# Expert FFN with gathered tokens: the scatter reads its row numbers from the loaded block instead of from GpSimd's copy

**Profile.** One profiled execution on the slowest core, in us unless ns is written; L12 is line 12 of the kernel. 1 busy time (PEld: TensorE's weight loads), 2 busy tenths in 40 slices (PEclk: granted clock), 3 DMA queues, 4 the chain that ended last, 5 costly groups with the idle time before them and its releaser, 6 DMA issues.

```text
span 467.5 us, 10779 instructions
## 1 busy us (share of the span) xinstructions
PE 297.0 (64%) x2723; PEld 264.8 (57%) x2724; DVE 364.2 (78%) x959; ACT 299.8 (64%) x614; POOL 310.2 (66%) x373
## 2 busy tenths in 40 slices
PE   1458979579114000007999999999999999980000
PEld 0448957567103000005999999999999999970000
DVE  6878989694786870003999999999999999990995
ACT  3678687930026160004999999999999999970763
POOL 2035777777777787750688888888888888884000
PEclk9999998775555555557999999999999999996555
DMA  6995111111111231114133323333233332212999
GB/s 176 252 354 162 51 46 53 51 47 51 61 54 53 73 131 51 51 45 114 36 99 91 95 84 90 93 93 90 81 91 83 98 89 87 64 48 66 368 350 302
DMA packets 54240, 51.14 MB, mean 109 GB/s; under 512 B 7517, under 2 KB 48813, under 8 KB 54214
## 3 DMA queue, kind: packets, MB, share of 16 engines
q1 hardware_dynamic: 45574, 33.98, 24.6%
q0 software_dynamic: 8640, 16.87, 11.0%
HBM read 28.49 MB, written 23.14 MB: 110 GB/s over the span
## 4 chain that ended last, share of the span: by engine, by line
PE 42%; POOL 29%; issue 10%; DMA 6%; DVE 5%; ACT 4%; SPq 2%; POOLq 0%; ACTq 0%; DVEq 0%
POOL pool L474 28%; PE bank L1281 20%; PE bank L1299 13%; PE bank L1304 6%; PE bank L1263 3%; DMA shared<-picked 3%; DVE res L1113 1%; ACT xt L562 1%; DMA pool<-rows,pos 1%; DVE res L1118 1%; DMA res<-in_x_dram 1%; ACT xn_first L579 1%; SPq L431 1%; ACT shared L646 1%; POOL picked L519 1%
## 5 line engine op out<-in xcount | busy, mean ns | idle before, releaser
L474 POOL DMA_INDIRECT pool<-rows,pos x128 | 135.6, 1059 | 63.1 <-issue 36.3
L646 ACT ACTIVATE shared<-bank,b1T,scl 128x256 f32<-128x256 f32 x284 | 136.9, 562 | 52.2 <-PE bank L1281 45.7
L519 POOL DMA_INDIRECT picked<-shared,kept x142 | 139.9, 986 | 43.1 <-issue 32.4
L1299 PE MATMUL bank<-w2p,shared 128*128 x568 | 105.3, 273 | 2.5 <-DVE shared L1050 2.5
L1281 PE MATMUL bank<-shared,w1p 128*128 128x256 f16 x852 | 106.1, 275 | 0.2 <-ACT shared L646 0.2
L1050 DVE SCALAR_TENSOR_TENSOR shared<-shared,scl 128x1024 f16<-128x1024 f32 x71 | 90.7, 1278 | 0.6 <-ACT shared L654 0.5
L1304 PE MATMUL bank<-w2p,shared 128*128 x568 | 89.8, 219 | 0.0
L1281 PEld LDWEIGHTS bank<-shared,w1p 128*128 x852 | 80.8, 98 | 9.5 <-issue 0.6
L1263 PE MATMUL bank<-ident,shared 128*128 128x128 f16 x284 | 28.1, 223 | 52.4 <-DMA shared<-pool 52.4
L1299 PEld LDWEIGHTS bank<-w2p,shared 128*128 128x128 f16 x568 | 55.5, 98 | 8.7 <-issue 3.1
L1304 PEld LDWEIGHTS bank<-w2p,shared 128*128 128x128 f16 x568 | 55.4, 98 | 1.6
(11 more groups left out here) (185 smaller groups left out, 429.2 us busy)
## 6 DMA issues: line engine op xcount, KB each, us to landing
shared<-pool SPq DMA_DIRECT2D x71, 129.0 KB, 2.1
shared<-picked SPq DMA_DIRECT2D x16, 512.0 KB, 6.5
res<-in_x_dram SPq DMA_DIRECT2D x8, 512.0 KB, 5.9
out_dram<-res SPq DMA_DIRECT2D x16, 256.0 KB, 5.7
picked<-shared,kept POOLq DMA_INDIRECT x142
w1f<-in_L_ffn_W_dram SPq DMA_DIRECT2D x1, 2048.0 KB, 10.4
w2f<-in_L_ffn_W_dram SPq DMA_DIRECT2D x4, 512.0 KB, 9.3
pool<-rows,pos POOLq DMA_INDIRECT x128, 2.3
```

The costliest lines, as they stand in the source:

```text
L474: po.indirect_dma_start(pool, bass.IndirectOffsetOnAxis(ap=pos[:, g, b, which:which + 1], axis=0), rows[:, g, b, :], None).then_inc(sent_s ...
L519: po.indirect_dma_start(picked, bass.IndirectOffsetOnAxis(ap=kept[:, n, a:a + 1], axis=0), ob[:, n, a, :], None, bounds_check=2 * N - 1, o ...
L646: ins = act.activation(hf[:, k % 2, c * UNIT:(c + 1) * UNIT], bank[2 * (k % 2) + c // 2][:, (c % 2) * UNIT:(c % 2 + 1) * UNIT], ACT.Gelu, ...
L1299: return pe.matmul(o[:, a * UNIT:(a + 1) * UNIT], hp[:, n % 3, 0, s], w2p[:, bass.ds(w + 2 * c * P, 2 * P)], start=(c == 0 and a == 0), st ...
```

**Starting point.**

| | us |
|---|---|
| median of three runs | 468.35 |
| the profiled execution's own time | 469.25 |
| its span in the trace | 467.5 |
| first and last store of the loop begin | 225.7, 426.9 |
| PE, DVE, ACT, POOL busy | 297.0, 364.2, 299.8, 310.2 |
| POOL: the two stores of a unit, all (L519, x142) | 139.9 |
| POOL: the copy of the numbers, all (L509, x71) | 30.6 |
| granted clock in the loop (240 to 410 us) | 1.00 |

**Task.**

```python
x = x + _L0_gnn_ref(_layernorm(x), adj, ...)       # changes 25 nodes of each batch
xn = _layernorm(x)                                 # and, inside the FFN, a second norm
weights, top_idx = top_k(softmax(xt @ Wr + br), 2) # normalised to sum 1
h = gelu(einsum('end,edh->enh', xn*ln_g + ln_b, W1) + b1)   # E=8, D=128, H=512
y = einsum('enh,ehd->end', h, W2) + b2
x = x + sum(weights * y[chosen experts])
```

**Patch.** The tile `kept`, GpSimd's copy into it and the semaphores `ids_kept` go. The stores read the row numbers in place, in the loaded block. A load into a buffer now waits for the stores of the unit six before, which used it, to have landed; before, it waited for that unit's turning and copy.

```diff
-        kept = sb("kept", [P, NB, HALVES], U32)
+        blk_ids = blk.rearrange("p k (a w) -> p k a w", a=HALVES)[:, :, :, W_ID:W_ID + 1].bitcast(U32)
...
-        ids_kept = [sem(f"ids_kept{k}") for k in range(NB)]
...
-                    sp.wait_ge(blk_T[k], done(k, UNROLL))
-                    sp.wait_ge(ids_kept[k], done(k, UNROLL))
+                    sp.wait_ge(stored[k], done(k, UNROLL, 16 * HALVES))
...
-            def keep(u, k, done):
-
-                po.wait_ge(blk_in[k], done(k, 0, 16))
-                if done(k, UNROLL) is not None:
-
-                    po.wait_ge(stored[k], done(k, UNROLL, 16 * HALVES))
-                po.sem_inc(going, 1)
-                po.tensor_copy(kept[:, k, :], blk[:, k, :].rearrange("p (a w) -> p a w", a=HALVES)[:, :, W_ID].bitcast(U32)
-                               ).then_inc(ids_kept[k], 1)
-
             def store(k, lag, done):
 
                 n = slot(k, lag)
                 po.wait_ge(evacuated[n], done(k, lag))
-                po.wait_ge(ids_kept[n], done(k, lag))
+                po.wait_ge(blk_in[n], done(k, lag, 16))
                 po.sem_inc(going, 1)
                 for a in range(HALVES):
-                    po.indirect_dma_start(picked, bass.IndirectOffsetOnAxis(ap=kept[:, n, a:a + 1], axis=0),
+                    po.indirect_dma_start(picked, bass.IndirectOffsetOnAxis(ap=blk_ids[:, n, a, :], axis=0),
                                           ob[:, n, a, :], None, bounds_check=2 * N - 1,
                                           oob_is_err=False).then_inc(stored[n], 16)
 
             def units(u, k, done):
-                keep(u, k, done)
                 if done(k, 3) is not None:
                     store(k, 3, done)
```

**Effect.** The kernel now needs 24.2% more time.

The changed kernel took 581.64 us (median of four runs, 578.38 to 584.33) against 468.16 us: ratio 1.242, 95% interval 1.236 to 1.249. It is 113.5 us slower. The direction was forecast, the size was not: 526 us was predicted, 560 us was the upper end.

A forecast was written before the change was run, and what follows sets the result against it. A two-unit ring of turning, evacuation, stores and load was to bound the loop: 3.8 us a unit against 2.85, 65 units paying some 0.93 us, 60 us, less 2.7 at the end: +57, so 526 us, range 503 to 560.

The forecast's parts named there:

- the copy as off the path: Expert loop, GpSimd: its 0.45 us copy a unit holds up nobody; removing it only lets the stores catch up.
- The ring: Expert loop: turning of block w, finished unit w-4, its stores, load of block w+2, its turning; spans two units.
- the length of the ring: Expert loop: 7.5 us for two units, 3.76 us a unit, against 2.85 before.
- allowance for wake-ups: Expert loop: 0.05 us added to 3.76 us a unit, giving 3.8.
- turning to the start of VectorE's copy: Expert loop, TensorE: turning a block takes 0.39 us.
- copy to the end of the evacuation: Expert loop, VectorE: 1.21 us from the start of its copy to the end of the last evacuation.
- evacuation to the first store: Expert loop: GpSimd begins a unit's first store some 0.3 us after the last evacuation ends.
- first store to second: Expert loop, GpSimd: 1.27 us from a unit's first store to its second.
- second store to the next load's issue: Expert loop: 2.25 us from the second store's start until SyncE has seen it land and issued the next transfer.
- load until the block is turned: Expert loop: the load of a block takes 2.1 us.
- the low clock: TensorE, three quarters busy, might get the lower clock at times, lengthening the ring; no size given, only the range leans that way.
- the end: Tail of the loop: GpSimd no longer behind, so some 2.7 us come back.

**Why the kernel became slower, and why by more than predicted.**

**Main cause: the load of a block now waits until the stores of the unit six before have landed.** With that wait moved alone, copy and copied numbers kept, the kernel took 571.9 us against 468.8 us for the kernel before, 103 us more; the changed kernel took 581.6 us, 113.5 us more. The 10 us between them go along with a lower clock in the changed kernel (0.80 to 0.81 in the mean of its executions, against 0.83 to 0.84 in three of the other's four and 0.80 in the fourth); what lowers it there was not tested. With the copy taken away alone, the loads waiting for the turning and the stores using fixed row numbers, so that the routing of results was left out, the kernel took 469.2 us, no difference. The prediction named this cause, and it named the copy as off the path. Both held.

**The ring.** The prediction said that in VectorE's order the last evacuation of unit w-4 stands behind the copy of the turned block w, so that block w leads to the store of unit w-4 and through it to the load of block w+2: one ring shared by two units. (The evacuation is the VectorE work that writes a unit's result into `ob`, where the store takes it.) The trace of the changed kernel shows this lap as the chain of waits, and turnings two units apart are 8.4 to 9.1 us apart in two laps of three. Six buffers look like six units of slack, but the pipeline between a load and the landing of its results had used up four of them. With TensorE kept busy by matmuls that nobody reads, the changed kernel took 571.1 us; with the last evacuation also put ahead of the copy in VectorE's order, 540.0 us. A fixed price for a store and a load in each unit, whatever the order, is ruled out by that.

**The step that failed first: the length of the ring.** The prediction summed 7.5 us, 7.6 with its allowance for wake-ups. A lap of the changed kernel's chain of waits, from VectorE's copy at 364.77 to its copy at 373.20, is 8.43 us:

| part of the lap | predicted | measured (us) |
|---|---|---|
| turning to the start of VectorE's copy | 0.39 | 0.43 |
| copy to the end of the evacuation | 1.21 | 1.20 |
| evacuation to the first store | 0.3 | 0.88 |
| first store to second | 1.27 | 1.48 |
| second store to the next load's issue | 2.25 | 2.44 |
| load until the block is turned | 2.1 | 2.00 |
| sum | 7.5 | 8.43 |

Most of it is one term. The prediction took the time from evacuation to store as some 0.3 us, which is what GpSimd shows between two stores, but there it never waited. A GpSimd that has been waiting needs 0.88 us from the end of the evacuation to the store. The kernel before had this figure at the start of its loop: the last evacuation of the first unit (start 224.32, 0.47 us) ended at 224.79, and the first store began 0.91 us later:

```profile
225.70 1.15 POOL L519 DMA_INDIRECT picked<-shared,kept  x1 [10.09 <-DVE shared L1076]
```

The first store of a unit is also longer than the prediction had it, 1.17 against 0.98 us. That is not the waiting: in the kernel with the evacuation ahead of the copy and TensorE kept busy, most first stores began after GpSimd had waited some 1.5 us, and took 0.98 us. The long ones go along with the split that VectorE runs behind the evacuation (1.28 us). In the changed kernel 69 of the 71 first stores began with 0.24 to 0.50 us of that split to go and took 1.09 to 1.36 us; in the kernel with both edits five stores began with some 1.13 us of it to go and took 1.99 us. What holds them was not tested. At 8.43 us a unit costs 4.22 us, 1.36 over the 2.85 of before: 87 us over the 64 steps from block 6 to block 70, where the prediction had 60 us over 65 units.

The Trainium skill, "DMA: Bandwidth & Descriptors", section "Anatomy of one DMA — SWDGE (gpsimd) path", puts a fixed 2.0 us on each transfer, mostly the receipt from the target memory ahead of the semaphore. The trace agrees roughly for the store: 2.29 us from its start until its landing counted. The load, which SyncE issues, landed after 1.95 us, so the ring holds two such latencies.

**The second miss: the low clock was left out of the sum.** The prediction said that an idle TensorE might get the lower clock and only leaned its range that way. It happened in a third of the laps, and the sum had nothing for it. In the changed kernel's window from 360 to 363 us the granted clock is 0.55, near the lower level of 1.2 GHz, after TensorE had waited for blocks in the units before; from 364 to 367 us it is 1.00, the level of 2.4 GHz. The 109.9 us that the loop grew between blocks 6 and 70, less the 87 us of the ring at 8.43 us, leave some 23 us. By an estimate from the laps some 15 of them lie in the third that takes 9.7 to 10.4 us, such as the one to the turning at 364.01, with slow matmuls in it; the others, 8.72 us in the mean, hold the rest. With TensorE kept busy by matmuls that nobody reads the clock stayed at 1.00 and the kernel took 571.1 us, 10.5 us less in spite of the added work. So the low clock costs at least 10.5 us, by the estimate that added work only costs time; the rest of the 23 us was not split further. The Trainium skill, "TensorE: Matmul & The Clock Gate", section "Part 1: The HAM clock gate", says that the throttled state is the default and that activity releases it; by that rule idle time is paid a second time, and the result with TensorE kept busy agrees.

**A third, small miss: the end.** The prediction counted 2.7 us back because GpSimd would no longer be behind when the loop ends. In the changed kernel the last store begins 3.5 us after the last evacuation (537.50 to 541.00) instead of 4.7 us. Only 1.2 us came back there, since the last evacuations, which no load holds up, end 2.3 and 1.9 us apart (533.30, 535.60, 537.50), faster than two stores in 2.57 us. With the copy gone alone nothing came back: there the lag was 4.8 us. GpSimd had lost some time once, at 388 us, and from then on one of a unit's two stores took 1.26 us instead of 0.98, so that the stores filled 2.84 of a unit's 2.85 us and nothing was caught up. It cost the loop nothing.

What stays open: the cause of the 10 us between the changed kernel and the one with the wait moved alone, and the cause of the longer stores.

**What to carry to other kernels.**

Before a buffer's release is moved to a later event, follow the new ring once: from the release through the refill to the next release, in the fixed order of each engine, and divide by the units between the first and the last, not by the number of buffers. Take each latency from a place where the engine had been waiting, since one that runs behind hides its start. And if the ring leaves TensorE idle, count the lower clock in the sum, not only in the range; an edit that shortens the ring can show next to nothing (4 us here) until the clock is held as well (31 us).

**What the runs showed of the hardware that was not expected.**

- GpSimd started a scatter 0.88 us after the evacuation that it waited for, against 0.30 us between two scatters with no wait. In the traces of this case a scatter took 0.98 us on GpSimd, but up to 1.36 us in the changed kernel and 2.02 us in the one with the evacuation moved, when it began while VectorE's 1.28 us split was running.
- GpSimd's copy of 128x2 numbers took 0.19 us where VectorE was idle (212.21 us) and 0.45 us in the loop. Its gapless 2.86 us a unit therefore looked like a limit that it was not: without the copy it was busy 45.8 instead of 50.3 us in 60, and the loop kept its pace. What stretched the copy was not tested.
- Eight added matmuls a unit, which nobody reads, made the changed kernel 10.5 us faster (581.6 to 571.1 us), at a granted clock of 1.00 instead of 0.86 to 0.94 in the loop.
